# Attention: spreading the row-maximum units over every slot of a group, six slots further ahead

### Which function is being tuned?

```python
qkv = _bn(_conv(v_norm, qkv_w))                  # 1x1 projection
attn = jnp.einsum('bhdn,bhdm->bhnm', q, k) * scale
attn = jax.nn.softmax(attn, axis=-1)             # over 1024 keys
out = jnp.einsum('bhdm,bhnm->bhdn', v, attn)
```

### What was edited?

The 64 maximum units of a group were dealt over slots 0 to 25 of the group before it, two or three in each slot, and slots 26 to 31 had none. Now each slot has two. Slots 0 to 25 take units 12 to 63 of the next group, and slots 26 to 31 take units 0 to 11 of the group after that, which has the same `g` in the next area. The very first group still deals all 64 over its slots 0 to 25, the last area's slots 26 to 31 take none, and the transpose stays in slot 28. VectorE's reductions follow the same list.

```diff
-            M_END = NT * HQ - 6
-            T_SLOT = M_END + 2
+            LEAD = 6
+            M_END = NT * HQ - LEAD
+            T_SLOT = 28
...
+            def ahead(slot, i, odd, g, first, last):
+
+                if slot >= M_END:
+                    return [] if last else [(i + 1, 1 - odd, g, 2 * (slot - M_END) + x) for x in range(2)]
+                if g and last:
+                    return []
+                units = share(slot, 0, M_END, MXN) if first and g == 0 else range(2 * (LEAD + slot), 2 * (LEAD + slot + 1))
+                return [(i + g, 1 - odd if g else odd, 1 - g, n) for n in units]
...
-                                if not (g and last):
-                                    mx = share(slot, 0, M_END, MXN)
-                                    for n in mx[:1]:
-                                        max_chunk(i + g, 1 - g, n)
-                                else:
-                                    mx = ()
+                                mx = ahead(slot, i, odd, g, first, last)
+                                for j, _, r, n in mx[:1]:
+                                    max_chunk(j, r, n)
...
+                                for j, _, r, n in mx[1:]:
+                                    max_chunk(j, r, n)
                                 if not (g and last):
-                                    for n in mx[1:]:
-                                        max_chunk(i + g, 1 - g, n)
...
-                                units = list(() if g and last else share(slot, 0, M_END, MXN))
+                                units = ahead(slot, i, odd, g, first, last)
...
-                                    if x < len(units):
-                                        max_unit(i + g, odd if g == 0 else 1 - odd, 1 - g, units[x])
+                                    for unit in units[x:x + 1]:
+                                        max_unit(*unit)
...
-                                for n in units[2:]:
-                                    max_unit(i + g, odd if g == 0 else 1 - odd, 1 - g, n)
+                                for unit in units[2:]:
+                                    max_unit(*unit)
```

### Where does the old version spend its time?

One profiled execution on the slowest core, in us unless ns is written; L12 is line 12 of the kernel. 1 busy time (PEld: TensorE's weight loads), 2 busy tenths in 40 slices (PEclk: granted clock), 3 DMA queues, 4 the chain that ended last, 5 costly groups with the idle time before them and its releaser, 6 DMA issues. The chain is left out here.

```text
span 4711.9 us, 75190 instructions
## 1 busy us (share of the span) xinstructions
PE 4000.2 (85%) x18884; PEld 1770.0 (38%) x18884; DVE 3285.4 (70%) x6558; ACT 2421.8 (51%) x4532; POOL 3452.9 (73%) x1737
## 2 busy tenths in 40 slices
PE   1999999999999999999489979688878888878887
PEld 0233223332333233232088644344434444434443
DVE  5777677676767677677122642588888888888887
ACT  0466566666656666666322543244444444444444
POOL 1499899898989989899633220477777777778776
PEclk9899999999999999999799989899999999999999
DMA  5111111111111111110287878699999999999998
GB/s 177 48 50 44 44 55 44 43 52 55 49 45 44 55 41 44 53 55 30 116 340 291 304 256 203 248 384 384 380 368 354 377 374 369 373 374 362 378 388 328
DMA packets 301218, 939.83 MB, mean 199 GB/s; under 512 B 40737, under 2 KB 74145, under 8 KB 290513
## 3 DMA queue, kind: packets, MB, share of 16 engines
q0 software_dynamic: 165888, 604.05, 33.4%
q1 hardware_dynamic: 133840, 330.43, 20.9%
q10 hardware_dynamic: 1152, 1.57, 0.1%
HBM read 780.62 MB, written 104.43 MB: 188 GB/s over the span
## 5 line engine op out<-in xcount | busy, mean ns | idle before, releaser
L1380 POOL DMA_INDIRECT gat<-gather_table,idc x1152 | 1348.1, 1170 | 549.4 <-issue 469.1
L568 DVE TENSOR_REDUCE nmx<-mring 128x1 f32<-128x512 f32 x2048 | 1273.8, 677 | 548.2 <-PE mring L677 548.1
L516 ACT ACTIVATE pr<-ering 128x512 f32<-128x512 f32 x2048 | 1136.3, 601 | 788.9 <-PE ering L697 779.0
L396 POOL TENSOR_TENSOR psum<-psum,pr 128x2048 f32<-128x2048 f32 x256 | 1158.2, 4524 | 55.0 <-POOL psum L396 29.7
L1496 PE MATMUL pac<-smt,wds 128*128 128x512 f32 x2304 | 1099.8, 623 | 25.7 <-ACT smt L1395 25.6
L697 PE MATMUL ering<-qs,ks 98*128 98x512 f16 x2048 | 780.3, 390 | 111.2 <-ACT pr L516 58.9
L677 PE MATMUL mring<-ks,qs 96*128 96x512 f16 x2048 | 782.2, 390 | 38.4 <-DVE nmx L568 26.6
L1395 ACT COPY smt<-ptr 128x512 f32<-128x512 f32 x576 | 335.6, 583 | 793.9 <-PE ptr L1508 792.6
L1448 DVE SCALAR_TENSOR_TENSOR pbb<-gat,wtc,pa 128x256 f32<-128x256 f32 x1152 | 514.6, 480 | 265.4 <-ACT pa L1405 251.5
L1508 PE MATMUL ptr<-cst,sm 128*128 128x128 f32 x2304 | 373.2, 288 | 325.4 <-DVE sm L1462 324.8
L396 POOL TENSOR_TENSOR psum<-pr 128x2048 f32<-128x2048 f32 x128 | 579.8, 4530 | 73.9 <-ACT pr L516 73.9
(11 more groups left out here) (126 smaller groups left out, 2809.0 us busy)
## 6 DMA issues: line engine op xcount, KB each, us to landing
toep<-toe SPq DMA_DIRECT2D x32, 2048.0 KB, 7.6
gather_table<-pix SPq DMA_DIRECT2D x64, 512.0 KB, 8.2
va<-v_pixel_major SPq DMA_DIRECT2D x40, 512.0 KB, 13.9
gat<-gather_table,idc POOLq DMA_INDIRECT x1152, 6.4
xs<-xa SPq DMA_DIRECT2D x16, 1024.0 KB, 4.7
xin<-xa SPq DMA_DIRECT2D x16, 1024.0 KB, 5.7
v_pixel_major<-vt SPq DMA_DIRECT2D x32, 512.0 KB, 3.3
attn_out<-yo SPq DMA_DIRECT2D x64, 256.0 KB, 2.4
```

The source lines that it names most:

```text
L396: gp.tensor_tensor(total, part[0] if x == 1 else total, part[x], ALU.add).then_inc(s_add, 1)
L516: act.activation(pr[:, step % NT, n % HQ, :], ering[n % 2][:, :], ACT.Exp).then_inc(s_e, 1)
L568: dve.tensor_reduce(nmx[:, g, n // CH, n % CH:n % CH + 1], mring[n % 3][:, :], AX.X, ALU.max, negate=True).then_inc(s_mf, 1)
L1380: gp.indirect_dma_start(gat[:, r, :, :].rearrange("p q c -> p (q c)"), None, tab, bass.IndirectOffsetOnAxis(ap=idc[:, e, u:u + 1], axis=0) ...
```

### What were the times without the change?

| | before |
|---|---|
| time, median of 3 runs | 4721.01 us (4720.9 to 4722.72) |
| the profiled execution, its own time | 4713.68 us |
| its span in the profile | 4711.9 us |
| PE busy over the span | 85% |
| DVE busy | 70% |
| ACT busy | 51% |
| POOL busy | 73% |
| granted TensorE clock, mean | 0.956 |

### Did it help?

Change in run time: +0.32%.

The change makes the kernel slightly slower: 4734.44 us (median of 20 runs, 4717.59 to 4745.06) against 4717.46 us for the kernel before in the same measurements (20 runs, 4706.27 to 4730.6). The ratio is 1.0032, with a 95% interval of 1.0022 to 1.0042.

The account below looks back on a forecast made before the run. TensorE's instruction order was to set attention's pace, with VectorE's five maximum reductions (3.4 us) bounding uncluttered pairs and score banks and exponentials the last six slots. Thirty-one groups times 2.6 us gave 80 us: 4640 us, range 4580 to 4705.

Parts of the forecast that it names:

- thirty-one groups times 2.6 us: Attention stage: evening out the maximum units saves 2.6 us in each of thirty-one groups, 80 us together, giving 4640 us.
- slower: Stacked rows miss slot 26 by over 3 us per group; net 1 us lost per group, 4752 us; chance 0.08.
- GpSimd's split and the DMA: The next group's stacked rows wait for GpSimd's split at about slot 20, then for DMA, before slot 26.
- An uncluttered pair: Two slots without projection, going from five maximum units to four: 3.35 to 3.05 us, about eight per group.
- one with a projection: Two slots that also hold a projection: about 0.2 us saved each, five such pairs per group.
- the prediction's own terms: Per group: about eight pairs save 0.3 us, five save about 0.2 us, three lose about 0.15 us; nearly 3 us.
- The last three pairs: A group's last six slots, formerly without maximum units at 2.88 us a pair, lose about 0.15 us per pair.
- the next limit: GpSimd, busy 60.2 us of a group's 67.1 us, leaves room but bounds the attention next.

### Why was the prediction wrong?

The forecast was 4640 us, some 80 us faster; measured were 4734.44 us against 4717.46 us, 17 us slower. The main cause: the first maximum unit of the next area now stands in slot 26, and the stacked Q and K rows that it reads have not landed by then. TensorE waits about 3.5 us in each of 15 groups 0, 52 us in all, and runs at 1.2 GHz instead of 2.4 GHz for a few us about the end of each such wait. Waits of 1.1 us in each of 15 groups 1 bring the sum to 69 us, but they are not shown to cost time: in a run that also took them away the time stayed the same, 4661.06 us. The number that shows it: with the copies of Q's high part alone issued earlier, and TensorE's order left as the change has it, the kernel took 4661.68 us, 73 us less. A wait for the same rows at the same place, put alone into the kernel before with no unit moved, lasted 2.1 to 3.2 us in each of 15 groups 0 and made it 55 us slower. So the change is a gain of about 60 us (4722.07 to 4661.68) and a loss of about 73 us. Within the attention alone the profiles give a gain of 57.7 us and a loss of 66.9 us, 9.2 us slower on balance; the rest of the 17 us lies in the stages behind it, which run the same code, and its cause stays open.

SyncE's copies at the end of a group 0 of the kernel before (K's low part last), and TensorE's first score tiles of slot 26 there (start us, us, engine, line, operation, out<-in, count):

```profile
1013.03 2.43 SPq L304 DMA_DIRECT2D qs<-qkh  x4
...
1025.71 3.18 SPq L304 DMA_DIRECT2D ks<-qkl  x4
...
1027.22 0.60 PE L697 MATMUL ering<-qs,ks 98*128 98x512 f16 x2
```

Point by point:

- The step that failed is the sum, thirty-one groups times 2.6 us, which took every new slot as free of waits. It had no term for when the rows of the next area land. The prediction did name their lateness as the way to a slower kernel (over 3 us in each group, 4752 us), but gave "slower" a chance of 0.08 without a row for the landing. The trace of the kernel before had that row, as shown above: there SyncE issued the 24 copies of a group 0 from 1013.03 us on and the last at 1027.5 us, with 2.8 us to landing, so the rows were in place at about 1030.3 us; slot 26 began at 1027.2 us. The unit would have come about 3 us too early already, and the faster slots of the change only make it worse.
- What makes the rows late was put down to GpSimd's split and the DMA. In groups 0 it is SyncE's queue: 24 copies at about 0.6 us each need some 15 us after the last tile's evacuation. With the copies of Q's high part issued earlier that wait went; with GpSimd's split moved forward as well the time stayed the same, 4661.06 us.
- Each long wait cost clock too. After the 3.5 us pause the granted clock was 0.64 over 4.7 us and matmuls stood 0.43 us apart; the pair behind the wait took 3.93 us, and 3.18 us once the long wait was gone. That is 0.75 us in each of 15 groups, 11 us that no list of waits contains. The pair with the wait is slowed by it too: it shrank by 3.51 us (7.46 to 3.95 us) when a wait of 3.5 us gave way to one of 0.58 us for VectorE. A whole group 0 shrank by 4.4 us, and 15 times that is nearly all of the 66.9 us.
- An uncluttered pair was to save 0.3 us and one with a projection about 0.2 us: nearly right. A pair with four units takes 3.10 us where five took 3.32 to 3.35 us, and pairs with a projection fell by 0 to 0.35 us. But the pairs of groups 1 between two projections, 3.44 to 3.57 us before, still take 3.44 us. In the kernel after, TensorE waits 0.37 us there for an exponential: ScalarE has two evacuations of 0.77 and 0.79 us beside four exponentials of 0.6 us, and it seems to set the length; no run tried it. So fewer pairs gained than were counted. Without the long wait a group 0 gained 1.5 us (68.7 to 67.2 us) and a group 1 without a loop turn 0.9 us (62.7 to 61.8 us), where 2.6 us were counted for each (the prediction's own terms add up to nearly 3 us, and it does not say why it took 2.6).
- The sum had no term for the loop's turns. The six groups 1 with a turn gained 4.6 us each (70.5 to 65.9 us), 3.7 us more than one without, which makes 22 us of the attention's 57.7 us: the idle time at the turns fell from 32.8 to 16.0 us, and the stretches at a granted clock of 1.2 GHz that go with them from 48 to 14 us. So it is in good part luck that the kernel gains as much as 60 us without the long wait: more than a third came from a place that the forecast did not look at, and why the turns became shorter was not tried.
- The last three pairs were to lose about 0.15 us each: too little. In groups 0 with the rows there in time the three pairs take 3.95, 3.18 and 3.96 us against 3.10, 2.88 and 3.74 us, 1.4 us more together instead of 0.45 us. Most of it is in the pair with unit 0, which waits 0.58 us for VectorE's reductions; they stand behind a reciprocal.
- GpSimd was named as the next limit: not shown either way. With the long wait gone a group takes 65.4 us on average, 67.2 us for groups 0 and 63.7 us for groups 1 (61.8 us without a turn), still above the 60.2 us that GpSimd was busy in the kernel before.

### What carries over to other kernels?

When work is pulled forward, look up in the trace when its inputs land at present, and compare that with the new place, not with the old; a slack that is there for the old consumer says nothing of the new one. Count the small DMAs that one queue has to issue: here 24 issues took 15 us while the data of each landed in 2 us, and starting eight of them when their own half was ready turned a loss of 17 us into a gain of 60 us. Spreading work evenly pays only in stretches that the spread engine really bounds: pairs that took 3.44 us with five units took 3.44 us with four. And a gain should be looked up where it falls: here more than a third of it lay at six turns of a loop, and not in the pairs that were evened out.

### What was not expected?

SyncE took 0.59 us (median) to issue each of these 64 KB copies, and the DMA engines were busy for only 0.41 of such a stretch, so the pace of the issues, more than the 2.0 us to landing, set when a group of 24 was complete. The Trainium skill, "DMA: Bandwidth & Descriptors", section "Rules for kernel authors", says that spreading DMAs over several issuing engines does not help bandwidth and only saves the sequencers' issue time; in this case issue time is what was short, but no run here issued them from a second engine.

TensorE's idle time at the loop's turns fell from 32.8 us (six turns, up to 5.7 us) to 16.8 us (six turns, up to 3.4 us) with the change, and was 16.0 us when SyncE copied Q's high part earlier as well. In the kernel before with those early copies and GpSimd's early split, but with its units not spread, it was 32.2 us, so the fall goes with the spread. The profile names nothing that TensorE waits for there, and why it halved was not tried.
